# Ternary quantisation: the group sums of a weight unit taken from sixteen bf16 matmuls to seven GpSimd additions and two f32 matmuls

### Which function is being tuned?

```python
def ternary_quant(w_fp32, g=64):
    w = w_fp32.astype(bfloat16)
    w_g = w.reshape(-1, g)
    scale = clip(mean(abs(w_g), axis=-1, keepdims=True), 1e-08, None)
    q = clip(round(w_g / scale), -1, 1)
    return (q * scale).reshape(w.shape)       # straight-through: the value is this

gate, up = split(x @ ternary_quant(w_gate_up).T, 2)     # w_gate_up: (16384, 2048) f32
h = silu(gate) * up
return rms_norm(h) @ ternary_quant(w_proj).T            # w_proj: (2048, 8192) f32
```

### What does the change do?

`blk4` becomes f32. GpSimd, in a new function `group_part`, adds the sixteen slices of |w| pairwise into `gsr`, [128, 2, 256] in f32, in seven additions of 128x512 that follow one another; TensorE adds the two slices left with two f32 matmuls. The group sum of unit u+1 and its quantisation move from before unit u's first block to behind it, on TensorE and on VectorE. To make room for `gsr`, the ring `gb` goes from four buffers to three and `hsq` from two to one, with the waits that belong to that. On GpSimd the parts of units 3 to 88 stand before the LayerNorm sums of the last eight units, those of units 89 to 95 between them. Left out below: the same `gb` and `hsq` edits in the second FFN, the new offsets of constants, and the semaphore's declaration.

```diff
@@ -83,7 +83,7 @@
     p = np.arange(128)
-    blk4 = (p[:, None] // 4 == p[None, :] // 4).astype(BF)
+    blk4 = (p[:, None] // 4 == p[None, :] // 4).astype(np.float32)
     tri = np.concatenate([p[:, None] >= p[None, :], p[:, None] <= p[None, :]], 1).astype(BF)
...
@@ -162,8 +162,9 @@
 
-    gb = sb("gb", RG, [128, 4, 512], BF16)
-    hsq = sb("hsq", RG + 4 * KB, [128, 2, 512], BF16)
+    gb = sb("gb", RG, [128, 3, 512], BF16)
+    hsq = sb("hsq", RG + 3 * KB, [128, 512], BF16)
+    gsr = sb("gsr", RG + 4 * KB, [128, 2, 256], F32)
     ssq = sb("ssq", RG + 6 * KB, [128, 3, 512], F32)
...
@@ -501,13 +503,12 @@
         def gsum(u):
-            te.wait_ge(a_abs, 2 * u + 2)
+            te.wait_ge(g_gsr, 7 * u + 7)
             if u >= 2:
                 te.wait_ge(v_s, u - 1)
-            for i in range(16):
-                li = te.matmul(bank(6 + u % 2)[:, 0:256], blk4[:, :], a2[u % 2][:, i, :],
-                               start=(i == 0), stop=(i == 15))
-            li.then_inc(p_gs, 1)
+            te.matmul(bank(6 + u % 2)[:, 0:256], blk4[:, :], gsr[:, 0, :], start=True, stop=False)
+            te.matmul(bank(6 + u % 2)[:, 0:256], blk4[:, :], gsr[:, 1, :],
+                      start=False, stop=True).then_inc(p_gs, 1)
 
...
@@ -577,20 +578,19 @@
                 te.wait_ge(a_msq, 3)
                 gsum(3)
         for u in range(3, NQU):
-            if u + 1 < NQU:
-                gsum(u + 1)
-            if is_gu(u):
-                for t in range(3):
+            if u == 88:
+                rms_sum(0)
+                rms_sum(1)
+            for t in range(3):
+                if u == 88 and t == 2:
+                    rms_sum(2)
+                if is_gu(u):
                     gate_up(u, t, False)
-            else:
-                if u == 88:
-                    rms_sum(0)
-                    rms_sum(1)
-                for t in range(3):
-                    if u == 88 and t == 2:
-                        rms_sum(2)
+                else:
                     for a in range(2):
                         proj(u, t, a)
+                if t == 0 and u + 1 < NQU:
+                    gsum(u + 1)
 
         te.wait_ge(g_sx, 48)
         te.wait_ge(g_sxx, 48)
...
@@ -840,13 +840,13 @@
             sc_e.wait_ge(p_ev, e + 1)
-            if g >= 4:
-                back = [x for x, o in enumerate(ORDER) if o[0] == "g"][g - 4]
+            if g >= 3:
+                back = [x for x, o in enumerate(ORDER) if o[0] == "g"][g - 3]
                 sc_e.wait_ge(v_ev, back + 1)
...
                 sc_e.wait_ge(g_xn, 6 * NGP)
-            sc_e.activation(gb[:, g % 4, :], bank(b), AF.Silu).then_inc(a_silu, 1)
+            sc_e.activation(gb[:, g % 3, :], bank(b), AF.Silu).then_inc(a_silu, 1)
 
...
@@ -1054,14 +1054,16 @@
             ve.wait_ge(a_silu, g + 1)
-            ve.tensor_tensor(h, gb[:, g % 4, :], bank(b + 1), op=ALU.mult).then_inc(v_ev, 1)
+            ve.tensor_tensor(h, gb[:, g % 3, :], bank(b + 1), op=ALU.mult).then_inc(v_ev, 1)
             ve.wait_ge(v_ev, e + 1)
-            ve.tensor_tensor(hsq[:, g % 2, :], h, h, op=ALU.mult).then_inc(v_hsq, 1)
+            if g >= 1:
+                ve.wait_ge(v_acc, g)
+            ve.tensor_tensor(hsq[:, :], h, h, op=ALU.mult).then_inc(v_hsq, 1)
             ve.wait_ge(v_hsq, g + 1)
             if u == 0:
-                ve.tensor_copy(ssq[:, t, :], hsq[:, g % 2, :]).then_inc(v_acc, 1)
-            else:
-                ve.tensor_tensor(ssq[:, t, :], ssq[:, t, :], hsq[:, g % 2, :], op=ALU.add).then_inc(v_acc, 1)
+                ve.tensor_copy(ssq[:, t, :], hsq[:, :]).then_inc(v_acc, 1)
+            else:
+                ve.tensor_tensor(ssq[:, t, :], ssq[:, t, :], hsq[:, :], op=ALU.add).then_inc(v_acc, 1)
 
...
@@ -1124,15 +1126,14 @@
             if t == 1:
                 quant(3)
         for m in range(3, NQU):
-            if m + 1 < NQU:
-                quant(m + 1)
-            if is_gu(m):
-                for t in range(3):
+            for t in range(3):
+                if is_gu(m):
                     gated(m, t)
-            else:
-                for t in range(3):
+                else:
                     for a in range(2):
                         evict(m, t, a)
+                if t == 0 and m + 1 < NQU:
+                    quant(m + 1)
 
         for t in range(3):
             variance(3 + t, (1, 5, 7)[t], lnr[:, t, :])
...
@@ -1307,7 +1310,23 @@
 
+        def group_part(u):
+
+            gp.wait_ge(a_abs, 2 * u + 2)
+            if u >= 1:
+                gp.wait_ge(p_gs, u)
+            z = a2[u % 2]
+            gp.tensor_tensor(gsr[:, :, :], z[:, 0:2, :], z[:, 2:4, :], op=ALU.add).then_inc(g_gsr, 1)
+            for k in range(2, 8):
+                gp.wait_ge(g_gsr, 7 * u + k - 1)
+                gp.tensor_tensor(gsr[:, :, :], gsr[:, :, :], z[:, 2 * k:2 * k + 2, :],
+                                 op=ALU.add).then_inc(g_gsr, 1)
+
+        group_part(0)
         for t in range(3):
+            if t == 1:
+                group_part(1)
+                group_part(2)
             gp.wait_ge(a_ln, 2 * t + 2)
...
@@ -1331,11 +1350,16 @@
 
+        gp.wait_ge(v_acc, 5)
+        for u in range(3, 89):
+            group_part(u)
         gp.wait_ge(p_ev, EV_END[87])
...
         for q in range(8):
+            if q < 7:
+                group_part(89 + q)
             if q >= 6:
```

More of the change, by code:

```diff
@@ L109, in build_program @@
     rope_d = dram("rope", [128, 2, TLOC], F32, "ExternalInput")
-    blk4_d = dram("blk4", [128, 128], BF16, "ExternalInput")
+    blk4_d = dram("blk4", [128, 128], F32, "ExternalInput")
     tri_d = dram("tri", [128, 256], BF16, "ExternalInput")
@@ L179, in build_program @@
     cst = RG + 13 * KB
[L180 to L186, removed]
+    blk4 = sb("blk4s", cst, [128, 128], F32)
+    tri = sb("tris", cst + 512, [128, 256], BF16)
+    onesf = sb("onesfs", cst + 1024, [128, 128], F32)
+    idn = sb("idns", cst + 1536, [128, 128], BF16)
+    onesb = sb("onesbs", cst + 1792, [128, 128], BF16)
+    vones = sb("voness", cst + 2048, [128, 48], BF16)
+    flag = sb("flags", cst + 2144, [128, 1], F32)
     pp = [nc.alloc_psum_tensor(f"pp{k}", [128, 1024], F32) for k in range(4)]
@@ L280, in build_program @@
     g_cast = sem("g_cast")
+    g_gsr = sem("g_gsr")
     g_one = sem("g_one")
@@ L977, in scalar_program @@
             sc_e.wait_ge(p_f2, k + 1)
-            if k >= 4:
-                sc_e.wait_ge(v_f2, k - 3)
+            if k >= 3:
+                sc_e.wait_ge(v_f2, k - 2)
             else:
                 sc_e.wait_ge(p_stat, 11)
-            sc_e.activation(gb[:, k % 4, :], bank(2 * (k % 4)), AF.Silu).then_inc(a_silu2, 1)
+            sc_e.activation(gb[:, k % 3, :], bank(2 * (k % 4)), AF.Silu).then_inc(a_silu2, 1)
         for t in range(2):
@@ L1272, in vector_program @@
                 ve.wait_ge(g_xn, 16 * NGP)
-            ve.tensor_tensor(hh, gb[:, k % 4, :], bank(2 * (k % 4) + 1), op=ALU.mult).then_inc(v_f2, 1)
+            ve.tensor_tensor(hh, gb[:, k % 3, :], bank(2 * (k % 4) + 1), op=ALU.mult).then_inc(v_f2, 1)
             ve.wait_ge(v_f2, k + 1)
-            ve.tensor_tensor(hsq[:, k % 2, :], hh, hh, op=ALU.mult).then_inc(v_hsq2, 1)
+            if k >= 1:
+                ve.wait_ge(v_acc2, k)
+            ve.tensor_tensor(hsq[:, :], hh, hh, op=ALU.mult).then_inc(v_hsq2, 1)
             ve.wait_ge(v_hsq2, k + 1)
             if v == 0:
-                ve.tensor_copy(ssq[:, t, :], hsq[:, k % 2, :]).then_inc(v_acc2, 1)
+                ve.tensor_copy(ssq[:, t, :], hsq[:, :]).then_inc(v_acc2, 1)
             else:
-                ve.tensor_tensor(ssq[:, t, :], ssq[:, t, :], hsq[:, k % 2, :], op=ALU.add).then_inc(v_acc2, 1)
+                ve.tensor_tensor(ssq[:, t, :], ssq[:, t, :], hsq[:, :], op=ALU.add).then_inc(v_acc2, 1)
         ve.wait_ge(a_ln, 19 + 2)
```

### What did one profiled run look like?

How to read it: one execution, slowest core, us unless ns; L and a number is a source line. 1 busy time by engine, 2 the same in 40 slices (tenths; PEclk the granted TensorE clock), 3 DMA queues, 4 the chain that set the end, 5 groups by cost and what they waited for, 6 DMA issues and landing times.

```text
span 4262.0 us, 51219 instructions; the slowest of 8 cores (4251.0 to 4262.0 us)
## 1 busy us (share of the span) xinstructions
PE 3977.6 (93%) x19646; PEld 1901.8 (45%) x19646; DVE 1984.4 (47%) x2694; ACT 1161.9 (27%) x1049; POOL 405.8 (10%) x273
## 2 busy tenths in 40 slices
PE   4799999999999999999988688886999999999999
PEld 1344444444444444444433344432444444444444
DVE  5655555555455554555599766515222222221111
ACT  4334423444334343234432146511000000000000
POOL 2100000000000000000066521173000000000000
PEclk8899999999999999999999899897999999999999
DMA  6144564436854468444578631260222222123332
GB/s 219 60 149 147 168 219 148 144 129 207 296 167 129 144 192 297 166 146 148 176 234 265 208 119 60 78 229 30 80 79 71 78 79 78 71 99 111 117 108 70
DMA packets 94510, 609.10 MB, mean 143 GB/s; under 512 B 9920, under 2 KB 10176, under 8 KB 30656
## 3 DMA queue, kind: packets, MB, share of 16 engines
q1 hardware_dynamic: 94272, 605.83, 42.7%
HBM read 438.02 MB, written 167.77 MB: 142 GB/s over the span
## 4 chain that ended last, share of the span: by engine, by line
PE 84%; DVE 7%; issue 6%; POOL 2%; ACT 1%; DMA 1%; DVEq 0%; SPq 0%; POOLq 0%; ACTq 0%
PE pp L532 31%; PE pp L755 20%; PE pp L543 12%; PE pp L782 10%; PE pp L508 4%; PE pp L646 3%; PE pp L721 1%; DVE part L1087 1%; POOL sxx L1388 1%; DVE qT L1192 1%; DVE xn L1027 1%; DVE part L1081 1%; DVE rtB L1189 1%; DVE rtA L1187 1%; DVE a L1039 0%
## 5 line engine op out<-in xcount | busy, mean ns | idle before, releaser
L532 PE MATMUL pp<-xn,wh 128*128 128x512 bf16 x6048 | 1320.9, 380 | 16.3 <-DVE wh L1049 16.3
L532 PEld LDWEIGHTS pp<-xn,wh 128*128 128x128 bf16 x6048 | 592.8, 98 | 720.6 <-issue 23.4
L755 PE MATMUL pp<-xn,wh 128*128 128x512 bf16 x4032 | 870.7, 379 | 0.0
L543 PE MATMUL pp<-hbuf,wh 128*128 128x512 bf16 x3072 | 682.3, 384 | 37.1 <-DVE part L1081 37.1
L755 PEld LDWEIGHTS pp<-xn,wh 128*128 128x128 bf16 x4032 | 394.6, 98 | 476.1 <-issue 0.8
L543 PEld LDWEIGHTS pp<-hbuf,wh 128*128 128x128 bf16 x3072 | 303.3, 99 | 405.1 <-issue 58.8
L829 ACT ACTIVATE a<-raw 128x2048 bf16<-128x2048 f32 x192 | 365.0, 1901 | 322.6 <-DVE wh L1049 322.6
L1057 DVE TENSOR_TENSOR hbuf<-gb,pp 128x512 bf16<-128x512 bf16 x192 | 131.5, 685 | 589.0 <-ACT gb L849 589.0
L835 ACT ACTIVATE wh<-raw 128x2048 bf16<-128x2048 f32 x192 | 364.7, 1900 | 6.3 <-PE pp L527 6.3
L849 ACT ACTIVATE gb<-pp 128x512 bf16<-128x512 f32 x192 | 114.4, 597 | 886.1 <-PE pp L532 882.3
L982 ACT ACTIVATE gb<-pp 128x512 bf16<-128x512 f32 x128 | 76.5, 598 | 800.0 <-PE pp L755 793.7
(11 more groups left out here) (135 smaller groups left out, 2728.2 us busy)
## 6 DMA issues: line engine op xcount, KB each, us to landing
raw<-wgu SPq DMA_DIRECT2D x128, 1024.0 KB, 8.0
cache<-wh SPq DMA_DIRECT2D x96, 1024.0 KB, 10.4
wh<-cache SPq DMA_DIRECT2D x96, 1024.0 KB, 4.8
part<-part SPq DMA_DIRECT2D x48, 1536.0 KB, 8.6
raw<-wp SPq DMA_DIRECT2D x64, 1024.0 KB, 8.2
raw<-wat SPq DMA_DIRECT2D x40, 1024.0 KB, 8.1
xst<-x_feat SPq DMA_DIRECT2D x6, 2048.0 KB, 15.5
xres<-x_feat SPq DMA_DIRECT2D x8, 1536.0 KB, 10.2
```

Source lines behind the costliest of these rows:

```text
L532: li = te.matmul(bank(b + a), w[:, i, 128 * a:128 * a + 128], xn[:, t, i, :], start=(i == 0), stop=(i == 15))
L543: li = te.matmul(bank(b), wh[u % 4][:, i, 128 * a:128 * a + 128], hbuf[:, i, t, :], start=(i == 0), stop=(i == 15))
L755: li = te.matmul(bank(b + a), wh[v % 4][:, i, 128 * a:128 * a + 128], xn3[:, i, 512 * t:512 * t + 512], start=(i == 0), stop=(i == 15))
```

### How long did it take before?

| | |
|---|---|
| median of 3 runs (lowest to highest) | 4262.08 us (4260.77 to 4903.99) |
| the profiled execution's own time | 4263.53 us |
| its span, slowest core (all cores) | 4262.0 us (4251.0 to 4262.0) |
| granted TensorE clock by core | 0.968 to 0.972 |
| busy: TensorE matmul, VectorE, ScalarE, GpSimd | 3977.6, 1984.4, 1161.9, 405.8 us |
| busy of the 1536 group-sum matmuls (L508) | 185.0 us |
| GpSimd busy in 150 to 2030 us | 0 us |

### What happened to the run time?

Run time stayed within half a per cent, up by 0.33%.

| | before | after |
|---|---|---|
| median | 4262.23 us | 4276.33 us |
| ratio to before, 95% interval | | 1.0033 [1.0019, 1.0047] |
| profiled span, slowest core | 4262.0 us | 4274.0 us |
| span by core | 4251.0 to 4262.0 us | 4263.4 to 4274.0 us |
| busy: TensorE, VectorE, ScalarE, GpSimd | 3977.6, 1984.4, 1161.9, 405.8 us | 3895.6, 2401.9, 1160.7, 1576.3 us |

TensorE lost 82 us of work and the kernel still grew by 14 us.

The account below looks back on a forecast made before the run. TensorE was taken to bound the kernel from unit 3 to unit 88, VectorE the last eight projection units. The terms gave 4262 - 64 + 48 + 7 = 4253 us; predicted 4255 us, range 4220 to 4315.

Parts of the forecast that it names:

- The saving in the middle: Units 3 to 88: two f32 matmuls, about 1.0 us, replace 16 of 1.75 us; 0.75 us saved in 85 units, 64 us.
- 3 us of margin: Same units: VectorE's quantisation starts a third of a unit later, still ends some 3 us before its weights are needed.
- The strongest rival of the forecast: Middle units: GpSimd and VectorE slow each other, TensorE waits 1.5 us a unit or more; about 4350 us; slower by over 2%: 0.12.
- The last eight units: Last projection units: VectorE waits for GpSimd's sums, 6.7 us in each of six units, about 8 us in the first; +48 us.
- The start: Before the middle: seven additions, 9 us, stand on the way to units 0 and 3; about +7 us.

### Why was the prediction wrong?

The forecast was 4255 us, 7 us faster than before; measured were 4276 us, 14 us slower. The time lies in the range (4220 to 4315 us), but on the other side of the kernel before. **The main cause of the outcome:** 71 us were gained in units 3 to 87, where TensorE had been busy without a gap, and 83 us were lost in two stretches where it had not been: 57 us in the last eight units of the first FFN and 26 us before unit 3. There GpSimd's seven additions, 9 to 10 us for a unit, stood in the chain of waits in place of matmuls of 1.75 us on an engine with time to spare. With the sums of units 0 to 3 and 89 to 95 back on TensorE, the kernel's profiled span was 4202.6 us.

**The saving in the middle: right mechanism, 7 us too small.** The forecast put two f32 matmuls of 256 columns at 1.0 us, half of the 1.96 us that two of 512 columns took; they took 0.86 us. (Those two stood right behind a wait. One of 512 columns without a wait took 0.87 us in the same trace, at 2129.18 us.) The stretch from unit 3 to unit 87 held 84 sums before and holds 85 now, so it should have become 84 x 1.75 - 85 x 0.86 = 73.9 us shorter. It became 71.0 us shorter, where 64 us were forecast. That TensorE would not wait there was right but for two units: it waited 1.0 us ahead of each of units 39 and 55, 2.0 to 2.6 us in all on every core, and never when all sums were on TensorE in the same order. The forecast gave the quantisation 3 us of margin. In the unit shown here it ended 0.5 us ahead:

Timeline of the changed kernel (start us, length us, the last column the idle time before):

```profile
691.98 2.36 DVE L1039 TENSOR_TENSOR a<-a,sc 128x2048 bf16<-128x2048 bf16 x2
...
693.16 2.19 POOL L1319 TENSOR_TENSOR gsr<-a 128x512 f32<-128x512 bf16 x1 [11.40 <-ACT a L829]
694.26 4.27 DVE L1043 TENSOR_TENSOR a<-a,sc 128x2048 bf16<-128x2048 bf16 x2
695.49 9.54 POOL L1322 TENSOR_TENSOR gsr<-gsr,a 128x512 f32<-128x512 f32 x5
698.46 4.27 DVE L1049 TENSOR_TENSOR wh<-a,wh 128x2048 bf16<-128x2048 bf16 x2
```

The weights are ready at 702.73 us, and the unit that needs them begins at 703.28 us (its group sum, at 710.19 us, stands behind 32 matmuls of 6.91 us). VectorE's passes take 2.13 us there instead of 1.22 us, and the seven additions 13.4 us instead of 8.9 us; their result is there at 706.60 us, 3.6 us ahead of the sum. The strongest rival of the forecast, a slowdown that both engines give each other, was thus real and used up nearly the whole margin, but it reached the path in two units only: the changed kernel and all the variants that kept GpSimd's sums there needed 1836.7 to 1836.9 us for the 85 units. The forecast's price for this rival, about 4350 us, does not follow from its terms: waits of 1.5 us in 85 units on top of its sum of 4253 us give 4381 us.

**The last eight units: right mechanism, 48 us forecast, 57 us measured.** The forecast let VectorE do two evictions, 7.3 us, and then wait for sums that come 14 us after the last eviction of the unit before, 6.7 us in each of six units. Measured were 7.86 us a unit (37.66 against 29.80 us). In the unit shown with the result the last eviction ended at 2192.27 us and the sum stood ready at 2207.59 us, 15.3 us later: 3.1 us for GpSimd's last LayerNorm sum, 9.9 us for the additions and 2.3 us to the end of the two matmuls. VectorE did two evictions in 6.8 us and was idle for 8.6 us. The mis-sized term is the matmuls, put at 1 us: they took 2.04 us, for TensorE had been idle for 13.64 us before them, and the granted clock was 0.50 from 2206 to 2208 us. It also gave 8 us to the first unit, for the quantisation of unit 89, which now stands behind unit 88's first evictions; with that order and all sums on TensorE the stretch was 11.5 us longer, 9.3 us of them in unit 88. With the sums of units 89 to 95 back on TensorE, 44.6 of the 57.4 us went away. With GpSimd doing the same additions one unit ahead of need, 29.1 us went away: that half of the loss was the place of the additions between the LayerNorm sums, not their amount. Of the 28.3 us that stayed, 11.5 are the order and about 17 still go with the additions.

**The start: the step that failed.** The forecast named two units, 0 and 3, with seven additions of 9 us on their way, but put the whole at +7 us, less than one string, and had no term for units 1 and 2. Measured were 26 us, and all of them came back with the sums of units 0 to 3 on TensorE (4249 us). No run parts them further, but for unit 0; the split below is read from the chains before and after, side by side:

- The quantisation of unit 0 began at 42.3 us instead of 40.7 us. With that sum alone back on TensorE, unit 3 began about 2 us earlier.
- The additions of unit 1, from 54 to 66 us, ran beside VectorE's share of the first LayerNorm. Its subtract and multiply steps took 1.6 us instead of 0.7 us until the additions were over; the twelve pairs took 21.2 us instead of 14.5 us. The quantisation of unit 1 began 7.2 us late.
- ScalarE makes the absolute values of unit 2 only after the second LayerNorm's statistics, which wait for that quantisation. Nine microseconds of additions stood directly behind them, and the quantisation of unit 2 began 15.7 us late.
- GpSimd's LayerNorm share, now behind these additions, met the quantisation of unit 2: the share took 14.7 us instead of 9.9 us, and the passes of the quantisation 12.8 us instead of 7.8 us. The next statistics matmuls began 20.5 us late.
- The additions of unit 3 begin only when five accumulations of the gated blocks are done. TensorE stood idle for 5.7 us before the group sum, and its next 32 matmuls took 8.93 us instead of 6.91 us. Less what the first 32 matmuls of this stretch gained (8.89 instead of 9.83 us) and the sum of unit 4, which stood ahead of this mark before (1.75 us), that is another 5.5 us. The absolute values of unit 3 were ready at 180.6 us, 13.7 us before its additions began, and `gsr` shares its place, in this part of the kernel, only with the mean of the third block, last read at 171.0 us. So this wait comes later than the data need; what an earlier one would give back, up to the 8.9 us of the idle time and what follows it, no run shows.

The two sides of the second step, as groups of VectorE's instructions while the first LayerNorm is applied. The changed kernel with units 0 to 3 on TensorE:

```profile
L1040 DVE TENSOR_TENSOR xn<-xst,lnr 128x512 bf16<-128x512 f32 x12 | 7.7, 678 | 0.0
L1036 DVE TENSOR_TENSOR xst<-xst,lnm 128x512 f32<-128x512 f32 x12 | 7.7, 678 | 0.0
```

The changed kernel:

```profile
L1023 DVE TENSOR_TENSOR xst<-xst,lnm 128x512 f32<-128x512 f32 x12 | 11.5, 997 | 0.0
L1027 DVE TENSOR_TENSOR xn<-xst,lnr 128x512 bf16<-128x512 f32 x12 | 10.6, 919 | 0.0
```

The three errors are -7, +9 and +19 us and make up the 21 us between forecast and result. The first two alone would have left the kernel at 4257 us, still faster; the 19 us at the start turned the sign. That the first two nearly cancel is luck.

### What carries over to other kernels?

Moving work from a full engine to an idle one pays only where the first engine is the one that everything waits for; find the stretches where it has gaps and leave the work there as it was. In those stretches price the moved work by its latency, a string of dependent instructions, and by its place in the new engine's order, not by its share of busy time. And where the work moves beside an engine whose reads it slows, look at the margin of that engine in every stage, for here 0.5 us of it was left in the unit shown and none in two of the 85, which the time alone did not show.

### What did the runs show of the hardware?

- **GpSimd and VectorE slow each other where VectorE reads both inputs from SBUF.** A GpSimd addition of 128x512 took 1.16 us alone and 1.95 to 2.20 us beside VectorE's quantisation; VectorE's bf16 pass of 128x2048 took 1.22 us alone and 2.13 us beside the additions. Together they did one of each in about 2.1 us, little less than the sum of both alone (2.4 us). VectorE's products with an input in PSUM did not slow: in the middle, L1057 took 685 ns before and 679 ns after, while `ssq` += `hsq`, both from SBUF, went from 692 to 958 ns. ScalarE's 1.90 us stayed. The Trainium skill, page "SBUF — State Buffer", section "Who interferes with whom", says that a VectorE instruction with two SBUF inputs contends with a GpSimd instruction that reads SBUF, and one with at most one SBUF input outside the two-port modes does not. The trace agrees, by the numbers just given.
- **An f32 matmul costs four bf16 ones.** 256 columns took 0.43 us in f32 at a granted clock of 1.00, and 1.75 / 16 = 0.109 us in bf16, with no gap for the f32 weights (two loads of 128x128 in 0.41 us, under the matmuls before). The Trainium skill, page "FP8 and Floating Point Precision", section "TensorE Precision Notes", gives true FP32 as four passes through the array; the trace agrees.
- **A short idle time of TensorE had an after-effect.** In the changed kernel the granted clock was 1.00 from 190 to 198 us, TensorE was busy for 0.34 of the 6 us up to 204 us, and then the clock was 0.50, the lower level (1.2 GHz), from 204 to 206 us. Columns: window, length, busy time and count of TensorE, of its weight loads, of VectorE, ScalarE and GpSimd, granted clock, share and rate of the DMA engines.

```profile
190.00:198.00 8.00, 7.94 (x37) 3.41 (x35) 1.80 (x3) 0.60 (x1) 3.46 (x3) 1.00 0.00 1
198.00:204.00 6.00, 0.34 (x1) 0.36 (x2) 3.33 (x3) 2.40 (x2) 4.87 (x4) 0.90 0.00 0
204.00:206.00 2.00, 2.00 (x6) 1.18 (x6) 0.18 (x1) 0.00 (x0) 0.00 (x0) 0.50 0.00 0
206.00:215.00 9.00, 9.00 (x35) 3.73 (x34) 7.14 (x7) 0.21 (x1) 0.00 (x0) 0.80 0.01 2
```

The group sum there took 2.04 us instead of 0.86 us and the 32 matmuls behind it 8.93 us instead of 6.91 us, so that 5.7 us of waiting cost 8.9 us.
